# A four-layer graph network: row gathers issued two at a time, each pair behind a wait on the column that a later engine has reached

### What does this kernel compute?

```python
def L0(x): ...            # GCN: sum over edges of h[src] * norm, layer norm, relu
def L1(x):                # three transformer convolutions, 2 heads of 128
    for l in range(3):
        k_j = (x @ Wk + bk)[src] + e ; q_i = (x @ Wq + bq)[dst]
        alpha = (q_i * k_j).sum(-1) / sqrt(128)
        a = softmax of alpha over the edges of one dst
        h = segment_sum((v[src] + e) * a, dst).mean(heads) + x @ Wskip + bskip
        x = layer_norm(x + elu(h))
def L2(x): ...            # SAGE: mean over neighbours, two products, batch norm
def L3(x):                # angle attention, 8 heads of 16, edge features of 128
    e = angle_emb @ We ; k_e = k[src] + e ; v_e = v[src] + e
    alpha = (q[dst] * k_e).sum per head / 4
    out = segment_sum(softmax(alpha over dst) * v_e, dst)
    beta = sigmoid([out, x_r, out - x_r] @ Wbeta)
    return x + relu(layer_norm(beta * x_r + (1 - beta) * out))
```

### Which lines change?

In `conv`, the wait for the record stays, and before each pair of gathers for column j of chunk n POOL also waits until column j of chunk n - 4 has been scored. In `angle`, the single wait for the transposes of chunk n - 4 becomes seven: before each pair of gathers for column j of chunk n POOL waits until column j of chunk n - 2 has been transposed. The seven scatters of chunk n - 10 no longer stand behind the 14 gathers: one follows each pair, and their two waits (`node_in`, `second.applied`) stand ahead of the chunk's first gather. The DMAs themselves are the same in number, size and addresses.

```diff
@@ conv, gpsimd @@
                     wait(pool, rec_in[i], (c.use(UB) + 1) * 16, passed)
                     for j in range(J):
+
+                        wait(pool, scored, c.count(J, j + 1 - 4 * J), passed)
                         pool.indirect_dma_start(xs[:, i, j, 0:D], None, table,
...
@@ angle, gpsimd @@
                     i, r = c.slot(UB), c.slot(RING)
                     if c.there:
                         wait(pool, rec_in[i], (c.use(UB) + 1) * 16, passed)
-                        wait(pool, turned, c.count(J, (1 - RING) * J), passed)
-                        for j in range(J):
+                    done = Chunk(k, t, u, -6)
+                    if done.there:
+                        wait(pool, node_in[done.slot(RING)], (done.use(RING) + 1) * 16, passed)
+                        wait(pool, second.applied, done.count(1, 1), passed)
+                    for j in range(J):
+                        if c.there:
+
+                            wait(pool, turned, c.count(J, j + 1 - 2 * J), passed)
                             for tile, f in ((xs, SRC), (xd, PLACE)):
                                 pool.indirect_dma_start(tile[:, r, j, :], None, table,
                                                         bass.IndirectOffsetOnAxis(ap=rec[:, i, f, j : j + 1], axis=0)).then_inc(got_in[r], 16)
-                    c = Chunk(k, t, u, -6)
-                    if c.there:
-                        wait(pool, node_in[c.slot(RING)], (c.use(RING) + 1) * 16, passed)
-                        wait(pool, second.applied, c.count(1, 1), passed)
-                        for j in range(J):
-                            pool.indirect_dma_start(k.out, bass.IndirectOffsetOnAxis(ap=nodes[:, c.slot(RING), j : j + 1], axis=0),
-                                                    o[:, c.slot(RING), j, :], None).then_inc(put_out[c.slot(RING)], 16)
+                        if done.there:
+                            pool.indirect_dma_start(k.out, bass.IndirectOffsetOnAxis(ap=nodes[:, done.slot(RING), j : j + 1], axis=0),
+                                                    o[:, done.slot(RING), j, :], None).then_inc(put_out[done.slot(RING)], 16)
```

### Where does the old version spend its time?

The page is one execution under the profiler, slowest core; times in us unless marked ns, Lnnn a source line. Parts: engine busy times, 40 slices in busy tenths (PEclk is TensorE's granted clock), DMA queues, the critical chain, the costliest instruction groups (busy, mean ns, idle before and its releaser), DMA issues. The chain is left out here.

```text
span 8425.0 us, 129552 instructions
## 1 busy us (share of the span) xinstructions
PE 5057.3 (60%) x25679; PEld 3605.6 (43%) x25679; DVE 6389.6 (76%) x29393; ACT 4772.3 (57%) x13649; POOL 5267.9 (63%) x5272
## 2 busy tenths in 40 slices
PE   4003333268888578888477766765990087767661
PEld 1002222256666366666355444543550065545450
DVE  9717777668888578888488888885777768877776
ACT  0017888657777467777366666663543356656562
POOL 7767777377767177766275555515764377777773
PEclk7555555589999799999698888877995598888885
DMA  3335656334444144444143333324656533333330
GB/s 101 100 100 116 131 130 129 86 110 150 147 139 144 70 129 152 147 139 141 63 129 125 124 125 119 126 100 133 203 173 212 172 108 108 106 99 106 100 102 29
DMA packets 480710, 1036.83 MB, mean 123 GB/s; under 512 B 226925, under 2 KB 232236, under 8 KB 479878
## 3 DMA queue, kind: packets, MB, share of 16 engines
q1 hardware_dynamic: 316102, 720.08, 26.7%
q0 software_dynamic: 163904, 309.78, 13.8%
HBM read 557.39 MB, written 472.92 MB: 122 GB/s over the span
## 5 line engine op out<-in xcount | busy, mean ns | idle before, releaser
L1511 POOL DMA_INDIRECT xs<-tab,rec x1176 | 1154.7, 982 | 916.4 <-DMA rec<-meta 590.0
L1513 POOL DMA_INDIRECT xd<-tab,rec x1176 | 1155.7, 983 | 358.4 <-issue 356.9
L1596 ACT ACTIVATE z<-p_a 128x512 f32<-128x512 f32 x1176 | 698.8, 594 | 650.9 <-PE p_a L1453 640.2
L1590 ACT ACTIVATE st<-xs,cb 128x128 f32<-128x128 f32 x2352 | 804.9, 392 | 353.8 <-DVEq L1701 353.8
L1453 PE MATMUL p_a<-ident,st 128*128 128x128 f32 x2352 | 530.9, 310 | 647.3 <-DVE st L1663 643.9
L1663 DVE SCALAR_TENSOR_TENSOR st<-st,cg 128x128 f32<-128x128 f32 x2352 | 720.9, 348 | 114.4 <-DVE norm L691 49.1
L1545 PE MATMUL p_y<-w_qk,xt 128*128 128x258 f32 x2352 | 794.6, 423 | 0.7 <-ACT xt L1581 0.5
L1542 PE MATMUL p_a<-w_own,xt 128*128 128x256 f32 x2352 | 782.9, 418 | 9.9 <-ACT xt L1581 9.8
L1453 PEld LDWEIGHTS p_a<-ident,st 128*128 128x128 f32 x2352 | 288.5, 152 | 1041.2 <-DVE st L1663 985.7
L1652 DVE CUSTOM_DVE_ANT_0 junk<-p_y,xs 128x129 f32<-128x129 f32 x2352 | 586.6, 287 | 107.7 <-PE p_y L1545 104.6
L1457 PE MATMUL p_m<-w_val,z 128*128 128x128 f32 x2352 | 614.5, 346 | 0.0
(11 more groups left out here) (693 smaller groups left out, 17011.4 us busy)
## 6 DMA issues: line engine op xcount, KB each, us to landing
states<-st SPq DMA_DIRECT2D x168, 910.0 KB
own<-tab SPq DMA_DIRECT2D x168, 448.0 KB
tab<-o SPq DMA_DIRECT2D x168, 448.0 KB
in<-tab SPq DMA_DIRECT2D x168, 448.0 KB
runs<-run SPq DMA_DIRECT2D x112, 448.0 KB, 2.9
res<-out SPq DMA_DIRECT2D x112, 448.0 KB
tab<-out SPq DMA_DIRECT2D x112, 448.0 KB
angles<-st SPq DMA_DIRECT2D x56, 532.0 KB
```

Of the source, the lines that this page charges most:

```text
L1511: pool.indirect_dma_start(xs[:, i, j, 0:D], None, table, bass.IndirectOffsetOnAxis(ap=rec[:, i, SRC, j : j + 1], axis=0)).then_inc(got_in[ ...
L1513: pool.indirect_dma_start(xd[:, i, j, :], None, table, bass.IndirectOffsetOnAxis(ap=rec[:, i, PLACE, j : j + 1], axis=0)).then_inc(got_in[ ...
L1590: ins = act.activation(state_of(r, j)[:, h, :], xs[:, c.slot(UB), j, 0:D], ACT.Copy, scale=co.b[:, c.slot(2), h, j : j + 1])
L1596: act.activation(z[:, c.slot(RING), j, :], p_a[two(c, j)][:], ACT.Copy).then_inc(st_copied, 1)
```

### How fast was the old version?

| | |
|---|---|
| time, median of 3 runs (lowest, highest) | 8413.58 us (8410.19, 8419.23) |
| profiled execution: time, span | 8426.64 us, 8425.0 us |
| busy over the span | DVE 76%, POOL 63%, PE 60%, ACT 57% |
| POOL instructions over the span | 5272 |
| 3100 to 4000 us (mostly the second conv): busy | PE 774.0, DVE 774.6, ACT 650.0, POOL 630.2 us |
| 5000 to 5700 us (mostly the third conv): busy | PE 466.6, DVE 603.3, ACT 448.6, POOL 280.1 us |
| 7000 to 7600 us (angle): busy | PE 424.2, DVE 487.9, ACT 370.3, POOL 463.9 us |

### Did it help?

Run time stayed within half a per cent, up by 0.25%.

| | before | after |
|---|---|---|
| median of 18 runs each (lowest, highest) | 8417.6 us (8410.2, 8425.2) | 8438.5 us (8429.9, 8447.5) |
| profiled execution: time, span | 8426.6, 8425.0 us | 8434.9, 8433.2 us |
| ratio, 95% interval | | 1.0025 (1.0017 to 1.0032) |

The kernel became slower by 0.25%, about 21 us between the medians. The two profiled executions differ by only 8 us, because that of before was a long one of its kind (8426.6 us against a median of 8417.6). Stage by stage: angle's first gather came at 6731.1 us before and 6720.8 us after, and from there to the end of the span it took 1693.9 us before and 1712.4 us after, +18.5 us.

The account below looks back on a forecast made before the run. The prediction took POOL's DMA issue to bound angle, and the first two convs to be close to that. It added 8 us for scatters, 3 for the lead and 3 for waits to 8413.6: 8428 us, range 8403 to 8460.

Parts of the forecast that it names:

- POOL bounds angle: Angle: POOL's 1176 DMAs, busy 1211.7 us, and fixed 0.30 us gaps fill nearly all the time.
- The waits find their values reached: Conv and steady-state angle: the new waits pass at once, with no more than 0.30 us of gap.
- the 3 us for them: Conv and angle: about 1500 more register waits at up to 0.01 us beyond what is hidden, +3 us.
- The lead of two chunks used up in the first ten: Angle's start: POOL takes 18 us a chunk, consumers 21 to 23; cost 0 to 10 us, say 3.
- Six scatters ahead of the last gather, +8 us: Angle's last chunk: six scatters now stand among the gathers, at 1.001 + 0.30 us each, +8 us.
- The other way that the prediction named: Angle: VectorE hold-ups of about 80 us halve, -40 us, giving 8388 us; faster by over 0.2% had chance 0.13.
- The sum: Whole kernel: +14 us on 8413.6 us, giving 8428 us.
- the case held likeliest, within 0.2%: Whole kernel: time changes by no more than 0.2%, chance 0.45.
- slower by over 0.2%: Whole kernel: time grows by more than 0.2%, chance 0.42.

### Why was the prediction close, and what it left out?

**The main cause.** The loss is the new order of the DMAs in angle, one scatter behind each pair of gathers instead of seven in a block behind 14 gathers. That order alone, with the old single wait for the transposes of chunk n - 4 and conv as before, made the kernel slower by 0.22% (0.13 to 0.31); the whole change by 0.25% (0.17 to 0.32). The column waits of angle alone gave 1.0003 (0.9994 to 1.0012), the conv half alone 0.9993 (0.9984 to 1.0002).

**POOL bounds angle: right.** In the trace after the change it issued 1104 DMAs between 6720.8 and 8203.4 us with no gap over 0.33 us. What a DMA costs POOL there counts in full.

**The waits find their values reached: right in angle, not quite in conv; and even the 3 us for them were too many.** The prediction said that a gather of chunk n is issued so late that column j of chunk n - 4 (conv) or n - 2 (angle) is long done, and priced 1500 more waits at 0.01 us. Where the column waits stood alone, the gap ahead of each DMA stayed 0.30 us and first to last gather took 1459.8 us, no more than the 1466.9 us before. In conv the value was not always there: with the conv waits alone the scoring was, by the profile, what ended the idle time at the head of 16 of the 168 chunks (over 0.5 us each, most of them about 9 us). But the record had made POOL wait there as long before, and the time did not grow (ratio 0.9993); with the whole change the gather groups kept their 2310 us busy and 1270 us idle. The Trainium skill, Perfetto Trace Analysis, section "DMA Instruction — SWDGE (GPSIMD)", has the sequencer go on to the next instruction while one waits in the queue; the 0.30 us in front of DMAs with and without a wait are in line with that, though they do not show the queue itself.

**The lead of two chunks used up in the first ten, where there are no scatters, 3 us: not there.** No gap above 0.33 us between any two DMAs, there or later, up to the last gather. The 21 to 23 us a chunk that the prediction gave the engines behind POOL came with no working, and no run measured them.

**Six scatters ahead of the last gather, +8 us: right in the count.** There are 1104 DMAs before the last gather instead of 1098, 6 x (0.99 + 0.30) = 7.7 us. The prediction spoke of the last chunk alone; in fact the gathers of every chunk that has scatters beside it end 8 us later in POOL's round, and that matters: with the new order kept and the last chunk alone put back in blocks, the last transpose began 26.7 us behind the last gather instead of 20.4, the end of the span came 234.4 us behind it instead of 229.5, and most of the 7.7 us was eaten up (ratio 1.0016, 1.0007 to 1.0025).

**What was missing: changing the kind of DMA.** The prediction priced every DMA as before. Undisturbed, a gather takes 0.97 us behind a scatter and 0.94 behind a gather, a scatter 0.99 behind a gather and 0.97 behind a scatter; and instead of 45 of each change of kind before the last gather there are 321. In blocks the 45 changes are a little dearer each (0.99 and 1.00 us). Counts times these values give 1044 us before and 1062.5 after, 18 us more, of which the six scatters are 6 and the changes of kind 12. About 3 us of it came back, since DMAs were held up a little less: what the durations exceed these values by fell from some 86 to 83 us. POOL's busy time up to the last gather rose from 1131.0 to 1146.1 us, 15.1 us: the six scatters are 6 and this is 9 (12 less 3). The undisturbed values are the same within 0.01 us in all eight traces; the 3 us are less than two traces of the same order differ by.

**The other way that the prediction named, that VectorE's operations hold POOL up half as much and the kernel gets 26 us faster: false.** The hold-ups do exist. Here are a large two-input operation of VectorE (DVE) in the kernel after, and the gather that POOL began under it, from the trace in order of time (start, duration):

```profile
7614.81 1.15 DVE L2463 TENSOR_TENSOR st<-st,cb 128x952 f32<-128x952 f32 x1 [0.23 <-DVE norm L691]
...
7615.26 1.54 POOL L2239 DMA_INDIRECT xs<-res,rec  x1 [0.30 <-issue]
```

The Trainium skill, GPSIMD Engine Reference, section "1. Specifications", says that GpSimd's way to SBUF is shared with VectorE and that VectorE instructions with two SBUF inputs contend for it; the gather's row agrees, 1.54 us, 0.57 over the usual 0.97. It ended 0.84 us behind the operation, and that is the rule in this trace: 107 DMAs of angle began under one of VectorE's three large TENSOR_TENSOR operations a chunk with more than 0.2 us of it to run, and 103 of them ended 0.8 to 0.9 us behind it, however early they had begun; the other four had begun just with it and ran undisturbed. Nearly all that is held up lies there: 124 of the 130 DMAs over 1.1 us up to the last gather, and 118 of 127 before the change. The order only passed the delay from `xd` (mean 1072 to 1001 ns) to `xs` and to the scatters (1019 to 1052, 1001 to 1059 ns). POOL stands still nowhere between the first and the last gather, so whatever its queue holds at that moment meets the operation; what was held up in all fell from some 86 to 83 us, not by half.

**The sum.** First to last gather: 1480.7 us as the mean of the three kernels with the new order in all chunks (1482.6, 1483.5, 1475.9), 1465.0 us for the three in blocks, +15.7. From the last gather to the end of the span: 229.3 to 229.9 us against 226.6 to 227.0, +2.7, nearly alike within each three; the scatters of the last chunk end 1.3 us later behind the last gather and the closing stage starts another 1.2 us later. Together +18.4 us, beside 18 to 21 us by the ratios of the timed runs. The prediction had +14, with 8 for the six scatters: it lacked the other 8 of the 15.7 (the changes of kind) and the 2.7, and had 6 that were not there (3 for the lead, 3 for the waits), and 14 + 8 + 2.7 - 6 is 18.7. That it came as near as it did is partly luck: 6 us too many hid part of 11 us too few. Its base was a median of three runs, 8413.6 us, and 18 runs gave 8417.6, another 4 us that have nothing to do with the change. So 8428 us was predicted and 8438.5 measured, inside the range of 8403 to 8460; the case held likeliest, within 0.2%, was missed by a little (0.25%, 0.17 to 0.32), and slower by over 0.2% had been given nearly the same chance.

**What stays open.** How the loss divides between the six scatters and the changes of kind is read from durations in the traces, and no timed run settles it: putting back the last chunk alone in blocks gave 1.0016 (1.0007 to 1.0025) where all chunks gave 1.0022 (1.0013 to 1.0031), and blocks with each chunk's seven scatters ahead of its gathers 1.0006 (0.9997 to 1.0015), intervals that overlap those they were to be told from. Why a change of kind costs POOL 0.02 to 0.03 us, and where the 2.7 us behind the last gather come from, was not tried.

### What carries over to other kernels?

When one engine issues without a pause, waits that spread its work out cannot help: it was spread out already, and the trace says so by its constant gaps (0.30 us here). What counts then is the order of its queue: put first what the next stage waits for (gathers), let work that nobody waits for (scatters) stand behind it in a block, and look at how long one instruction takes behind each kind of predecessor. Before taking a few microseconds off the last chunk, check how long the engine behind it had waited there (6.7 us here), and whether the engines behind that one would be ready: here TensorE got its gathers in time, then waited 7.3 us for ScalarE, and of 7.7 us at most 2.8 came back.

### What did the runs show of the hardware?

- An indirect gather of 128 rows of 512 B took POOL 0.94 to 0.95 us behind another gather and 0.97 us behind a scatter; a scatter 0.97 us behind a scatter and 0.99 to 1.00 us behind a gather (medians of the traces; the gather behind a scatter in the new order: behind a block of scatters it took 0.99 us at least, and most were held up).
- Register-valued waits that are already reached, one ahead of each pair of indirect DMAs, left the 0.30 us gap between them as it was.
- An indirect DMA that POOL began while one of VectorE's large fp32 TENSOR_TENSOR operations (128 x 896 or 128 x 952, 1.1 us) had over 0.2 us to run ended 0.8 to 0.9 us behind that operation (103 of 107 in the kernel after). Under BATCH_NORM_STATS2 (1.4 us) 101 DMAs began, and none took over 1.0 us.
- Profiled executions of kernels whose conv part was the same reached angle between 6721 and 6731 us: stage times of single profiles carry some 10 us of their own, half of the effect studied here.
